# Weaving two stages of a decoder in finer slots, with a third buffer for the up values

**Profiler page.** One profiled execution on the slowest core, in us unless ns is written; L12 is line 12 of the kernel. 1 busy time (PEld: TensorE's weight loads), 2 busy tenths in 40 slices (PEclk: granted clock), 3 DMA queues, 4 the chain that ended last, 5 costly groups with the idle time before them and its releaser, 6 DMA issues. The chain is left out here.

```text
span 1799.3 us, 23492 instructions
## 1 busy us (share of the span) xinstructions
PE 1208.7 (67%) x7112; PEld 724.7 (40%) x7112; DVE 1113.9 (62%) x3528; ACT 841.1 (47%) x2133; POOL 187.3 (10%) x334
## 2 busy tenths in 40 slices
PE   0366658775659666668656596567786877778787
PEld 0355325453336353245443263343443343335332
DVE  7956637685549586367756394925765675576534
ACT  3133637644539536367436394224443632454333
POOL 2022100040100131000401000200110020002000
PEclk9987868876869878779678797678797889789888
DMA  6000011001110001110001101000000000000000
GB/s 240 3 1 13 35 55 53 9 1 41 37 54 24 8 1 47 36 71 7 2 29 45 50 31 34 0 1 14 1 1 7 14 0 0 20 0 0 6 1 6
DMA packets 35240, 44.77 MB, mean 25 GB/s; under 512 B 13890, under 2 KB 25620, under 8 KB 34726
## 3 DMA queue, kind: packets, MB, share of 16 engines
q1 hardware_dynamic: 35110, 43.24, 7.1%
HBM read 34.90 MB, written 8.34 MB: 24 GB/s over the span
## 5 line engine op out<-in xcount | busy, mean ns | idle before, releaser
L1336 ACT ACTIVATE a_p<-a_p,a_mn 128x512 f32<-128x512 f32 x256 | 182.5, 715 | 60.8 <-DVE a_mn L1365 60.7
L1365 DVE CUSTOM_DVE_ANT_0 a_p<-ps,nbias 128x512 f32<-128x512 f32 x256 | 167.7, 684 | 60.4 <-PE ps L1289 60.0
L1297 PE MATMUL ps<-k_small,a_p 128*128 128x128 f32 x1024 | 162.5, 284 | 5.0 <-DVE a_pt L1265 3.8
L1297 PEld LDWEIGHTS ps<-k_small,a_p 128*128 128x128 f32 x1024 | 125.8, 146 | 55.6 <-issue 22.2
L1289 PE MATMUL ps<-a_ks,a_qs 72*128 72x512 bf16 x256 | 102.7, 414 | 63.1 <-DMA a_qs<-q_parts 63.1
L1002 ACT ACTIVATE c_p<-ps,c_mn 128x154 f32<-128x154 f32 x256 | 96.0, 432 | 46.5 <-DVE c_mn L1043 46.5
L2217 DVE TENSOR_TENSOR e_h<-e_h,e_g 128x512 f32<-128x512 f32 x64 | 44.0, 687 | 108.3 <-ACT e_g L2146 107.8
L1043 DVE TENSOR_REDUCE c_mn<-ps 128x2 f32<-128x308 f32 x128 | 57.4, 472 | 57.9 <-PE ps L916 57.9
L1265 DVE COPY a_pt<-ps 128x512 f32<-128x512 f32 x128 | 87.9, 687 | 4.7 <-PE ps L1297 4.7
L2138 ACT ACTIVATE e_h<-ps,k_cols 128x512 f32<-128x512 f32 x64 | 44.0, 687 | 96.2 <-PE ps L2057 87.5
L916 PE MATMUL ps<-c_ks,c_qs 72*128 72x154 bf16 x256 | 42.5, 264 | 66.9 <-DMA c_qs<-q_parts 55.0
(11 more groups left out here) (486 smaller groups left out, 2971.8 us busy)
## 6 DMA issues: line engine op xcount, KB each, us to landing
c_qs<-q_parts SPq DMA_DIRECT2D x16, 288.0 KB
a_ks<-k_parts SPq DMA_DIRECT2D x48, 96.0 KB
a_qs<-q_parts SPq DMA_DIRECT2D x16, 288.0 KB
e_ew<-in_experts SPq DMA_DIRECT2D x8, 258.0 KB, 2.7
k_fwd<-in_fwd SPq DMA_DIRECT2D x1, 2048.0 KB
k_inv<-in_inv SPq DMA_DIRECT2D x1, 2048.0 KB
e_ew<-in_experts SPq DMA_DIRECT2D x8, 256.0 KB, 3.9
q_parts<-c_qparts SPq DMA_DIRECT2D x4, 384.0 KB, 2.6
```

Source lines behind the costliest of these rows:

```text
L1297: mm = eng.transpose(ps[:, 4 + n % 3, k * P:(k + 1) * P], p[:, n % 8, k * P:(k + 1) * P], K["ident"])
L1336: eng.activation(p[:, n % 8, :], p[:, n % 8, :], ACT.Exp, bias=mn[:, n:n + 1], scale=-1.0, accum_out=rs[:, t, h:h + 1]).then_inc(s["p"], 1)
L1365: eng.tensor_tensor_reduce(p[:, n % 8, :], ps[:, g, :], K["nbias"][:, at:at + S], 1.0, 3.0e38, ALU.add, ALU.min, mn[:, n:n + 1]).then_inc( ...
```

**Old kernel.**

- time, median of 3: 1792.85 us (1789.74 to 1798.13)
- profiled execution, its own time: 1801.06 us
- its span: 1799.3 us
- TensorE busy (matmul): 1208.7 us, 67%
- VectorE busy: 1113.9 us, 62%
- ScalarE busy: 841.1 us, 47%
- GpSimd busy: 187.3 us, 10%
- mean granted TensorE clock: 0.817 of full speed
- first matmul of phase two (L1649): at 1109.9 us

**Task.**

```python
x = _layernorm(x + _L1_attn_ref(x, ...))
x = _layernorm(x + _L1_xattn_ref(x, ctx_768, mask_BxS_bf1, mask_BxS2_bf1, ...))
x = _layernorm(x + _L1_ffn_ref(x, ...))

# _L1_xattn_ref
scores = where(vision_mask, einsum('bthd,bghd->bhtg', Q, K) / sqrt(DH), -inf)
topv, topi = top_k(scores, 32); probs = softmax(topv); attn_mean = scatter(probs).mean(heads)
c_t = (attn_mean @ V) * text_mask
x = layernorm(x_text, g_norm_in, b_norm_in)
x = x * (1 + mod_gate * scale_in) + mod_gate * shift_in
y = s4d(x, ...);  y = y * (1 + mod_gate * scale_out) + mod_gate * shift_out
xt = x_text + y
xt = xt + gelu(layernorm(xt, g_ffn, b_ffn) @ W1 + b1) @ W2 + b2
return layernorm(xt, g_norm_out, b_norm_out)

# _L1_ffn_ref, two hops j
gate = xf @ router_W[j] + router_b[j];  sel = top 2 of gate + gate_bias[j]
weights = softmax(where(sel, gate, -inf))
h = xf @ exp_Wup + exp_bup;  h = silu(h @ exp_Wg + exp_bg) * h;  eo = h @ exp_Wdown + exp_bdown
combined = sum_e weights_e * eo_e;  s = the same with the shared weights, summed over 2
y = xf + combined + share_out
xf = y * rsqrt(mean(y * y) + 1e-6) * norm_w[j]
```

**Modification.** All in phase two. The slot lists of both stages become longer. A unit of the mixture (up, gate, Silu, product, spread, down) now reaches over slots k to k + 2 instead of i and i + 1: up and gate as before, the product h*g one slot later, spread two slots and down two slots after the gate; the router's transposes move from the second to the third unit slot. `h` has three buffers instead of two. Every norm has the slots in, stats, apply and emit instead of in, root and back. In the text stage the score tiles use two pairs of PSUM banks in turn, one tile of scores is issued ahead, and the input norm moves behind the scores, into the first tile's top-k rounds. The text stage's tile `hn` is dropped (it shares `xn`).

```diff
-TEXT = ([("o in", 2.5), ("o root", 2.0), ("o back", 2.0), ("proj", 4.0), ("sc0", 2.5), ("sc1", 2.5), ("nin root", 2.0),
-         ("sc2", 2.5), ("nin back", 2.0), ("sc3", 2.5)]
+TEXT = ([("o mm", 1.0), ("o in", 2.0), ("o stats", 2.5), ("o apply", 2.5), ("o emit", 2.0), ("proj", 4.0),
+         ("sc0", 1.5), ("sc1", 2.5), ("sc2", 2.5), ("sc3", 2.5), ("sc4", 2.5)]
...
-         + [("at", 2.0), ("ct", 1.5), ("film", 2.0), ("xit", 2.0), ("dft", 2.5), ("y", 4.0), ("inv", 5.0), ("text", 3.5),
-            ("ffn root", 2.0), ("ffn back", 2.0), ("h1a", 2.5), ("h1b", 2.5), ("h2", 3.0), ("out in", 2.5),
-            ("out root", 2.0), ("out back", 2.0), ("sum in", 2.5), ("sum root", 2.0), ("sum back", 2.0)])
+         + [("at", 2.0), ("ct", 1.5), ("film", 2.0), ("xit", 2.0), ("dft", 2.5), ("y", 4.0), ("inv", 5.0)]
+         + [(f"{part} {n}", us) for n in ("ffn", "out", "sum")
+            for part, us in ([("in", 2.0), ("stats", 2.5), ("apply", 2.5), ("emit", 2.0)]
+                             + ([("h1a", 2.5), ("h1b", 2.5), ("h2", 2.0)] if n == "ffn" else []))])
...
         for t in range(T):
-            yield TEXT_AT[f"sc{t}"]
+            yield TEXT_AT[f"sc{max(t - 1, 0)}"]
             if t == 0:
                 eng.wait_ge(s["qk"], 1 + XH)
+            elif t == 1:
+                eng.wait_ge(s["v"], 2)
             else:
-                eng.wait_ge(s["scr"], t)
+                eng.wait_ge(s["scr"], t - 1)
             for half in range(2):
-                mm = eng.matmul(ps[:, half, 0:2 * M], qt[:, t * P:(t + 1) * P],
+                mm = eng.matmul(ps[:, 2 * (t % 2) + half, 0:2 * M], qt[:, t * P:(t + 1) * P],
...
-            if t == 0:
-                eng.wait_ge(s["v"], 2)
-                norm_turn(eng, ps, nin)
-            if t == 2:
-                yield TEXT_AT["nin back"]
-                norm_return(eng, ps, nin)
+        yield TEXT_AT["sc4"]
+        eng.wait_ge(s["scr"], T)
+        norm_turn(eng, ps, nin)
+        yield TEXT_AT["mr2 0"]
+        norm_return(eng, ps, nin)
...
     def scalar(eng):
-        yield TEXT_AT["o root"]
+        yield TEXT_AT["o stats"]
         norm_root(eng, own)
+        yield TEXT_AT["o apply"]
         norm_apply(eng, ps, own)
-        yield TEXT_AT["o back"]
+        yield TEXT_AT["o emit"]
         norm_emit(eng, ps, own)
...
-        yield TEXT_AT["nin root"]
-        norm_root(eng, nin)
-        norm_apply(eng, ps, nin)
-        yield TEXT_AT["nin back"]
-        norm_emit(eng, ps, nin)
         yield TEXT_AT["mr0 0"]
         for t in range(T):
             eng.wait_ge(s["neg"], t + 1)
             for h in range(XH):
                 eng.activation(e[:, t, h, :], sc[:, t, h, :], ACT.Exp, bias=neg[:, t, h:h + 1]).then_inc(s["e"], 1)
+        yield TEXT_AT["mr1 0"]
+        norm_root(eng, nin)
+        yield TEXT_AT["mr2 0"]
+        norm_apply(eng, ps, nin)
+        yield TEXT_AT["mr3 0"]
+        norm_emit(eng, ps, nin)
...
-            for part, us in ([("gates", 3.0)] + [(f"unit{i}", 3.2) for i in range(NU)]
-                             + [("down", 2.0), ("in", 3.0), ("root", 2.0), ("back", 2.0)])]
-           + [("post in", 2.5), ("post root", 2.0), ("post back", 2.0)])
+            for part, us in ([("gates", 2.0), ("route", 4.0)] + [(f"unit{k}", 3.2) for k in range(NU + 2)]
+                             + [("in", 2.0), ("stats", 2.5), ("apply", 2.5), ("emit", 2.0)])]
+           + [("in post", 2.0), ("stats post", 2.5), ("apply post", 2.5), ("emit post", 2.0)])
...
-            for i in range(NU):
-                yield MIXTURE_AT[f"unit{i} {j}"]
-                if i + 1 < NU:
-                    up(i + 1)
-                gate(i)
-                if i == NSH - 1:
+            for k in range(NU + 2):
+                yield MIXTURE_AT[f"unit{k} {j}"]
+                if NSH <= k - 1 < NU:
+                    spread(k - 1)
+                if k >= 2:
+                    down(k - 2)
+                if k + 1 < NU:
+                    up(k + 1)
+                if k < NU:
+                    gate(k)
+                if k == NSH:
...
-                if i >= NSH:
-                    spread(i)
-                if i:
-                    down(i - 1)
-            yield MIXTURE_AT[f"down {j}"]
-            down(NU - 1)
...
             yield MIXTURE_AT[f"in {j}"]
             norm_turn(eng, ps, hops[j])
-            yield MIXTURE_AT[f"back {j}"]
+            yield MIXTURE_AT[f"apply {j}"]
             norm_return(eng, ps, hops[j])
...
                 eng.wait_ge(s["hid"], n + 1)
-                if n >= 2:
-                    eng.wait_ge(s["h2"], n - 1)
-                eng.activation(h[:, n % 2, :], ps[:, UP, :], ACT.Identity, bias=weights(ORDER[i])[3])\
+                if n >= 3:
+                    eng.wait_ge(s["h2"], n - 2)
+                eng.activation(h[:, n % 3, :], ps[:, UP, :], ACT.Identity, bias=weights(ORDER[i])[3])\
...
-            yield MIXTURE_AT[f"gates {j}"]
+            yield MIXTURE_AT[f"route {j}"]
             hidden(0)
-            for i in range(NU):
-                yield MIXTURE_AT[f"unit{i} {j}"]
-                if i + 1 < NU:
-                    hidden(i + 1)
-                silu(i)
+            for k in range(NU + 1):
+                yield MIXTURE_AT[f"unit{k} {j}"]
+                if k + 1 < NU:
+                    hidden(k + 1)
+                if k < NU:
+                    silu(k)
...
-            for i in range(NU):
-                yield MIXTURE_AT[f"unit{i} {j}"]
-                gated(i)
-                if i == 0:
+            for k in range(1, NU + 1):
+                yield MIXTURE_AT[f"unit{k} {j}"]
+                gated(k - 1)
+                if k == 1:
```

More of the change, by code:

```diff
@@ L1626, in text_tiles @@
                         ("ct", [P, S]), ("fb", [P, 4]), ("film", [P, 4, S]), ("xi", [P, S]), ("xo", [P, S]),
-                        ("asum", [P, M]), ("xit", [P, T, P]), ("y", [P, NF // P, P]), ("hn", [P, S]), ("z", [P, S])):
+                        ("asum", [P, M]), ("xit", [P, T, P]), ("y", [P, NF // P, P]), ("z", [P, S])):
         tiles[name] = sb(name, shape)
@@ L1636, in text_stage @@
     m8, neg, e, rs, r, dg, at, atr, ct = [C[n] for n in ("m8", "neg", "e", "rs", "r", "dg", "at", "atr", "ct")]
-    fb, film, xi, xo, asum, xit, y, hn, z = [C[n] for n in ("fb", "film", "xi", "xo", "asum", "xit", "y", "hn", "z")]
+    fb, film, xi, xo, asum, xit, y, z = [C[n] for n in ("fb", "film", "xi", "xo", "asum", "xit", "y", "z")]
+    hn = xn
     m = sc[:, :, :, :].rearrange("p t h m -> p (t h m)")[:, 0:4 * S].rearrange("p (n t d) -> p n t d", n=4, t=T)
@@ L1646, in tensor @@
     def tensor(eng):
-        yield TEXT_AT["o in"]
+        yield TEXT_AT["o mm"]
         for h in range(2):
@@ L1650, in tensor @@
                        start=True, stop=True).then_inc(s["o"], 1)
+        yield TEXT_AT["o in"]
         norm_turn(eng, ps, own)
-        yield TEXT_AT["o back"]
+        yield TEXT_AT["o apply"]
         norm_return(eng, ps, own)
@@ L1713, in tensor @@
             eng.wait_ge(s["xitc"], t + 1)
-            if t == 0:
-                eng.wait_ge(s["scr"], T)
             for f in range(NF // P):
@@ L1728, in tensor @@
         mm.then_inc(s["inv"], 1)
-        yield TEXT_AT["text"]
+        yield TEXT_AT["in ffn"]
         norm_turn(eng, ps, nffn)
-        yield TEXT_AT["ffn back"]
+        yield TEXT_AT["apply ffn"]
         norm_return(eng, ps, nffn)
@@ L1742, in narrow @@
             return eng.matmul(ps[:, 0, :], K["x1_w2"][:, f, :], hg[:, f, :], start=(f == 0), stop=(f == FT - 1))
-        yield TEXT_AT["h1a"]
+        yield TEXT_AT["h1a ffn"]
         eng.wait_ge(*upto(nffn, "out", 2))
@@ L1746, in tensor @@
         widen(1)
-        yield TEXT_AT["h1b"]
+        yield TEXT_AT["h1b ffn"]
         widen(2)
@@ L1750, in tensor @@
         widen(3)
-        yield TEXT_AT["h2"]
+        yield TEXT_AT["h2 ffn"]
         for f in range(1, FT):
@@ L1755, in tensor @@
         for n, at_ in ((nout, "out"), (post, "sum")):
-            yield TEXT_AT[f"{at_} in"]
+            yield TEXT_AT[f"in {at_}"]
             norm_turn(eng, ps, n)
-            yield TEXT_AT[f"{at_} back"]
+            yield TEXT_AT[f"apply {at_}"]
             norm_return(eng, ps, n)
     def scalar(eng):
-        yield TEXT_AT["o root"]
+        yield TEXT_AT["o stats"]
         norm_root(eng, own)
+        yield TEXT_AT["o apply"]
         norm_apply(eng, ps, own)
-        yield TEXT_AT["o back"]
+        yield TEXT_AT["o emit"]
         norm_emit(eng, ps, own)
@@ L1806, in scalar @@
             eng.activation(xit[:, t, :], ps[:, 2, 3 * P:4 * P], ACT.Copy).then_inc(s["xitc"], 1)
-        yield TEXT_AT["ffn root"]
+        yield TEXT_AT["stats ffn"]
         norm_root(eng, nffn)
+        yield TEXT_AT["apply ffn"]
         norm_apply(eng, ps, nffn)
-        yield TEXT_AT["ffn back"]
+        yield TEXT_AT["emit ffn"]
         norm_emit(eng, ps, nffn)
         for f in range(FT):
-            yield TEXT_AT["h1a" if f < 2 else "h1b"]
```

(101 more changed lines are left out.)

**Estimate beforehand.** It took cross-engine waits inside slots, chiefly TensorE's idle time, to bound the woven passes. 1793 less 25 (passes) less 3 (hops alone) gave 1765; it predicted 1766 us, 8 times in 10 between 1738 and 1797.

**After the run.** The edit cost 1.3% of the run time.

| | before | after |
|---|---|---|
| time, median | 1794.88 us (4 runs) | 1819.04 us (4 runs) |
| range of the runs | 1789.74 to 1798.13 | 1817.39 to 1819.15 |
| ratio, 95% interval | | 1.013 [1.011, 1.0149] |
| span of the profiled execution | 1799.3 us | 1817.2 us |
| TensorE, VectorE, ScalarE busy | 1208.7, 1113.9, 841.1 us | 1210.0, 1113.2, 838.5 us |

The change made the kernel 24 us slower. The busy times of the whole kernel hardly moved (by under 3 us an engine), so the time was lost in waits.

What follows compares the result with a forecast made beforehand.

Steps and rivals of the forecast that it cites:

- the work stays: Last 690 us, phase two: the change leaves the engines' work as it is and moves only waits.
- what bounds a pass is waits between the engines: Woven passes: no engine is full; cross-engine waits inside a slot bound them, TensorE idle about 100 us over three passes.
- a quarter of TensorE's 100 idle us back, 25 us: Three woven passes: most of VectorE's removed waiting is not the end's to gain, so TensorE regains 25 us.
- VectorE's 69.6 us of waiting for the Silu: Woven passes, 440 us window: a wait aimed at by putting the h and g product a slot behind its Silu.
- ScalarE's 49.4 us for the up matmul: Woven passes, 440 us window: a wait aimed at; the third h buffer lets the up matmul's eviction run ahead.
- the spread a slot behind the product: Expert units: spread and down were taken to stand one slot behind VectorE's product; no separate size given.
- the aimed waits: Woven passes, 440 us: VectorE's 69.6 us for the Silu and ScalarE's 49.4 us for the up matmul.
- counter case: Woven passes: more slots, shifted marks and norm returns sharing their factors' slot expose long chains by 7 us a pass, 1814 us.
- slower only 0.16: Whole kernel: chance given to slower by over 0.5%, against 0.66 for faster by over 0.5% and 0.18 for within 0.5%.
- The gain of 3 us in the block alone: Final expert block: one more up and gate before the router's transposes, about 2 us a hop, 3 us net for two hops.

**Why the prediction was wrong.**

Main cause of the outcome: one wait of TensorE. The change moves the text stage's input norm behind the scores and puts its return, the transposes on TensorE, into the slot of the factors that they need. VectorE comes to these factors only after a round of the top-k search, and in the changed kernel then waits 2.47 us more for the norm's root, which ScalarE takes behind sixteen exponentials (5.13 us) and a table load (1.28 us). In each woven pass TensorE stood still in its queue for it, 6.79 and 1.54 us, with expert matmuls behind it that need nothing of that norm. With the return alone put two slots later and its two outputs behind it, the changed kernel took 1799.15 us instead of 1819.04, 20 us of the 24; in the two profiled executions the three passes became 13.3 us shorter. With the score tiles and the input norm of before, the rest of the change kept, it took 1798.33 us. The kernel before with only that norm's later half moved became 9 us slower (1804.99 us against 1795.68), and there the root was done 6 us before the factors: the exponentials are not what this wait needs, the shared slot is.

That the work stays and that what bounds a pass is waits between the engines was right for the change as a whole: the busy times moved by under 3 us an engine, and the passes went from 160.7 to 167.4 us each, of which 5.9 us are idle time of TensorE.

The step that failed first: "a quarter of TensorE's 100 idle us back, 25 us", from VectorE's 69.6 us of waiting for the Silu and ScalarE's 49.4 us for the up matmul in 440 us of the woven passes (1260 to 1700 us). TensorE's idle time in the three passes rose instead, from 111.6 to 129.3 us. In the same window VectorE's wait for the Silu was still 59.9 us, and 43.0 us for the spread matmul were added: the prediction had the spread a slot behind the product, and the description of the change has it two slots behind the gate, but in the code both stand in the same slot (only the down comes one later), so VectorE's next wait in line became TensorE. ScalarE's wait for the up matmul rose to 81.8 us. And where the aimed waits did shrink, nothing was gained: with the longer units and the third h buffer set against the text stage of before, VectorE waited 33.6 us for the Silu and 22.5 us for the spread in the three passes, where it had waited 76.8 us for the Silu. TensorE's idle time stayed at 111.7 us, and the kernel was 9 us slower (1803.57 us against 1794.09). What was read as removable was a wait of an engine with idle time left, and TensorE did not wait for it.

The step that was mis-sized: the prediction named the right place as its counter case (a norm's return that shares a slot with the factors it needs, 7 us a pass, 1814 us), and that is nearly what was measured, 7 us a pass. But it had that as the case against and gave slower only 0.16. It didn't follow this one norm through the queues: the move was in the diff, and the rounds of the top-k search, the 5.13 us lump and the 1.28 us load that its factors now stand behind were in the trace before.

The gain of 3 us in the block alone did not come either: from the first hop's router matmul to its last down it took 31.5 us (1712.48 to 1743.94) and takes 32.1 us (1729.55 to 1761.66). The extra up and gate did run ahead of the router's transposes, but then TensorE stood 1.33 us for ScalarE's copy of the router's weights ahead of the first spread, where before it stood 0.69 us ahead of the transposes. A unit still takes 3.09 us from down to down, as these rows of the chain after the change show (start, duration, what; before them those of the kernel before):

```profile
1739.81 1.06 PE ps L2089 x2
...
1743.94 1.12 PE ps L2089 x2
```

```profile
1751.34 1.05 PE ps L2098 x2
...
1754.43 1.05 PE ps L2098 x2
...
1761.66 1.12 PE ps L2098 x2
```

What stays open: the 4 to 5 us by which the changed kernel is still slower once the return is out of the way (ratios 1.0023 and 1.0026, both intervals above 1). With the return later TensorE's idle time in the passes is 113.6 us against 111.6, and with the score tiles and input norm of before it is 106.2 us, so what is left is mostly longer busy time (375.4 and 378.9 us against 370.4 us for the same matmuls). Single waits did grow within it and weren't tried alone: TensorE's for GpSimd's FiLM result, 26.8 us in the passes with the return later against 7.4 us before, and the one in the return of the text stage's first norm, which now also shares a slot with its factors, 4.4 us a pass against 2.1 in the last two passes before. Open too is what makes the changed text stage cost 52 us with the units of before, even with the return later, where the longer units leave 5. There VectorE waits 136.3 us for the Silu in the three passes, with the longer units 63.5 us. So the longer units are worth much on the changed text stage and cost 9 us on the old one; which part of the text half needs them was not taken apart.

**What to carry to other kernels.**

When instructions of two programs share in-order queues, follow each moved instruction to the engine that runs furthest ahead: a transposition on TensorE that waits for a chain over ScalarE and VectorE blocks everything queued behind it, and putting it two slots later gave 20 us here. Give such a return a slot of its own behind its factors. Moving a consumer one slot back moves its wait if its other producer is put into that slot too; look for the wait that takes over. And a wait that shrinks on an engine with idle time left gains nothing by itself: ask first whether the busiest engine waits for it. Try the halves of such a change alone and together, since here they did not add: 9 and 66 us alone, 24 us together.

**What the runs showed of the hardware.**

After TensorE's long wait (6.79 and 1.54 us) the next pair of down matmuls took 2.08 us, the lower clock level, where other pairs take 1.12, and the granted clock over those 40 us was 0.70 instead of 0.83. The length of the wait doesn't decide it alone: in the changed kernel with the return two slots later, the up and the gate after a wait of 3.61 us took 2.07 and 2.05 us, and the same stretch of the pass had 0.83:

```profile
1589.43:1629.43 40.00, 26.66 (x115) 16.15 (x114) 34.30 (x192) 16.89 (x38) 7.52 (x14) 0.83 0.00 0
```

The Trainium skill's page "TensorE: Matmul & The Clock Gate" (Part 1: The HAM clock gate) has the clock follow how busy the array has been. The trace agrees in sign between the kernels before and after, with 29.76 us busy of 40 at 0.83 and 25.45 us at 0.70; with 26.66 us, close to the second, the clock was still 0.83.
